# Merging two instruction blocks of an eight-core image network, with semaphores cleared inside the second attention and exchanges reordered behind shifts

## The chip, the cores and the metric

The kernel runs on all 8 cores of one Trainium2 chip, one image of the batch on each core, and no core talks to another. The time is that of the slowest core, in microseconds. Each core has five engines with queues of their own: PE (TensorE), DVE (VectorE), ACT (ScalarE), POOL (GpSimd) and SP (SyncE, which here only issues transfers). They meet through semaphores: an instruction waits until a semaphore has reached a value.

## The reference

Four layers run on an image x of 96 channels by 32 by 32 pixels. Each is added to its input and reads a group-normalised x:

```python
x = x + _L0_conv_ref(_gn(x), ...)   # attention, 8 heads of 12, over 1024 pixels
x = x + _L1_conv_ref(_gn(x), ...)   # attention whose k and v come from bilinear samples at learned offsets
x = x + _L2_conv_ref(_gn(x), ...)   # RWKV mixing: k, v, r, two scans (forward, backward), 3x3 convolution
x = x + _L3_conv_ref(_gn(x), ...)   # depthwise 13x13 and 3x3 convolutions

def _gn(v, G=32, eps=1e-05):
    g = v.reshape(B_, G, C_ // G, H_, W_)
    m = jnp.mean(g, axis=(2, 3, 4), keepdims=True)
    s = jnp.var(g, axis=(2, 3, 4), keepdims=True)
    return ((g - m) / jnp.sqrt(s + eps)).reshape(v.shape)

# attention, per head:
attn = jax.nn.softmax(jnp.einsum('bhnd,bhmd->bhnm', q, k) * scale, axis=-1)
out = jnp.einsum('bhnm,bhmd->bhnd', attn, v)

# mixing, the forward of its two scans over the 1024 pixels:
p = jnp.maximum(pp, u + kt)                       # running maximum: the first scan
y = (exp(pp - p) * aa + exp(u + kt - p) * vt) / (exp(pp - p) * bb + exp(u + kt - p))
```

## The kernel before

x stays in SBUF as 96 partitions by 1024 pixels through all four layers. The stages are first attention (l0), sampling (samp), second attention (l1), mixing (l2) and depthwise (l3). Each stage returns one function per engine, and `in_one_block` calls these functions one stage after the other inside one block, so that an engine passes from stage to stage as soon as its own waits allow. The program has two such blocks. The first holds l0, samp and l1. Behind it, `semaphores_free` (L1458) has GpSimd clear the semaphores that the three stages used and then holds all engines at a barrier. The second block holds l2 and l3, which use the same semaphore numbers anew and also the memory that the attention buffers gave back.

**Normalisation** (`Norm`, L86 to L120) opens each of the four layers. VectorE takes statistics of x in two halves (L86), aggregates them (L90, L91), PE averages over the groups (L115), VectorE computes minus the variance (L97), ScalarE takes the Sqrt (L120), and VectorE computes the reciprocal (L102) and refines it (L104, L106). Then VectorE writes xhat. Around its one product PE runs matmuls on zeros (`keep_clock`, L156), which only keep it busy: for the third layer four before the product and eight behind it.

**ScalarE's tables.** A function such as Sqrt or Exp needs its table. The compiler puts a table load of its own ahead of the first instruction that uses another table; the kernel does not write it. For the third layer one load stands ahead of the Sqrt (L120), the next ahead of an Exp (L1138).

**Attention.** Two heads form a pair and four pairs are made. PE builds stacks of q and k of a pair (L289), ScalarE or VectorE moves them to SBUF, and SP copies each half of a stack's partitions to the other half of `swapped` (L580, an exchange: four transfers of 256 KB for each pair), so that odd heads can be read from the other rows. The work then runs in steps of one block of 128 queries. In step k PE computes a tile of products for the row maxima (L315), and VectorE reduces them (L482). Behind the eighth step of a head, VectorE has the row maxima of the head (L490), PE turns them (L322), VectorE splits them in two parts (L497, L503), and SP writes them as two further rows of q (L588, the shift, 8 KB). Eleven steps (`LEAD`) behind the maxima PE computes the scores with the shift in them (L339), ScalarE takes the exponentials (L457), and two steps later PE weighs v with them (L351). At a head's end ScalarE reads the sum (L451), VectorE turns it and inverts the denominator (L510, L515), GpSimd divides (L569), and for each pair VectorE turns the result back (L519). A projection (L361) and the additions into x (L544) end the stage.

**SP's order** in an attention is the order of its code: first the exchanges of all four pairs, each as soon as its stack is there, then the shifts of heads 0 to 7, the last two twice.

**Mixing** begins with the normalisation. Then PE computes the product with the weights of k (L1022), and VectorE runs the first scan (L1191), on which f1, the second scan and all further scans depend. GpSimd sets the borders of xhat and of the states (L1747 to L1754) and fills gains (L1303, L1305). SP loads the toeplitz matrices of the last stage (L1737). In the second block ScalarE, GpSimd, PE and SP start behind the barrier and wait only for what their own operands need.

Of the kernel before, what the change touches and what calls it, by code (L numbers as in the profile page):

```python
# [6 lines left out]

# [12 lines left out]
CORES, C, H, W = 8, 96, 32, 32  # L20
# [5 lines left out]
DMA_INC = 16  # L26

HEADS, HEAD_DIM = 8, 12
# [183 lines left out]
def attention(nc, tag, bufs, x, mean, rstd, ident, warm, copies, v_source, v_weights, proj, proj_bias, sems,  # L212
# [4 lines left out]
    with ExitStack() as ctx:  # L217
# [54 lines left out]
        def low_rows(t, h):  # L272
            return (stacks, swapped)[h % 2][t][0:HEAD_ROWS, h // 2, :]
# [275 lines left out]
        def gpsimd(pool):  # L549
            if here:  # L550
                do("gpsimd first", pool)
                for i in range(2):
                    ins = pool.memset(top[i][:, SHIFT_ROWS * CHUNKS:P], 0.0)
                ins.then_inc(S["top_set"], 1)
            do("gpsimd", pool)

            def by_block(tile):
                return tile[:].rearrange("p (b r) -> p b r", r=32)

            if here:  # L560
                for i in range(2):
                    ins = pool.memset(by_block(two_heads[i])[:, :, PAIR_DIM:32], 0.0)
                ins.then_inc(S["pair_set"], 1)
                pool.wait_ge(S["pair_set"], 1)
            for h in range(HEADS):
                if h % 2 == 0 and h >= 4:
                    pool.wait_ge(S["normed"], h // 2 - 1)
                pool.wait_ge(S["inv_done"], h + 1)
                pool.tensor_tensor(by_block(two_heads[h // 2 % 2])[:, :, h % 2 * HEAD_DIM:(h % 2 + 1) * HEAD_DIM],  # L569
                                   by_block(turned[h % 2])[:, :, 0:HEAD_DIM],  # L570
                                   inv[h % 2][:].unsqueeze(2).broadcast_to([P, QUARTER // 32, HEAD_DIM]),
                                   ALU.mult).then_inc(S["divided"], 1)

        def sync(sp):
            do("sync first", sp)
            for pair in range(PAIRS):
                for t in range(2):
                    sp.wait_ge(stack_out[t], outs(pair))
                    for to, of in ((0, HEAD_ROWS), (HEAD_ROWS, 0)):
                        sp.dma_start(swapped[t][to:to + HEAD_ROWS, pair, :].bitcast(F32),  # L580
                                     stacks[t][of:of + HEAD_ROWS, pair, :].bitcast(F32)).then_inc(swap_in[pair], DMA_INC)
            for k in range(STEPS):
                if turn_of_step(k) is None:
                    continue
                h = turn_of_step(k)
                sp.wait_ge(swap_in[h // 2], 4 * DMA_INC)
                sp.wait_ge(S["ring_taken"], turn_item(k) + 1)
                sp.dma_start(high_rows(0, h)[PRODUCT_ROWS:ALL_ROWS].bitcast(F32), shift[h % 2][:].bitcast(F32)).then_inc(shift_in[h % 2], DMA_INC)  # L588
                if shifts_of(h) == 2:
                    sp.dma_start(low_rows(0, h)[PRODUCT_ROWS:ALL_ROWS].bitcast(F32), shift[h % 2][:].bitcast(F32)).then_inc(shift_in[h % 2], DMA_INC)  # L590
            do("sync", sp)

# [361 lines left out]
def rwkv(nc, tag, bufs, x, mean, rstd, norm, next_norm, x_ready, weights, const, eps, warm, cols, set_states, states, sems, prefetch):  # L954


    with ExitStack() as ctx:
# [58 lines left out]
        def tensor(pe):  # L1016
# [14 lines left out]

            norm.tensor(pe, regions[3][0:C, 0, 0:2], regions[3][:, 1, :])
            pe.wait_ge(S["xhat_ready"], 1)
# [75 lines left out]
        def scalar(act):  # L1109
# [21 lines left out]
            def take_conv(i):  # L1131
# [3 lines left out]
                               scale=cols["bn_scale"]).then_inc(S["conv_out"], 1)  # L1135

            norm.scalar(act)
            act.activation(std[0:C, 0:1], cols["u"], ACT.Exp).then_inc(S["table_loaded"], 1)  # L1138
# [161 lines left out]

        def gpsimd(pool):
            set_states(pool)
            pool.memset(all_ones[:], 1.0).then_inc(S["gains_set"], 1)  # L1303
# [3 lines left out]

        def sync(sp):
            prefetch(sp)

# [134 lines left out]
def program(nc, t, out, scratch):  # L1445
    with ExitStack() as ctx:
# [11 lines left out]

        def semaphores_free():

            nc.clear_and_free_semaphores(in_use)
            nc.all_engine_barrier()
            in_use.clear()

# [237 lines left out]
        def put_taps(sp):  # L1702
# [20 lines left out]
                                sems)  # L1723
        second_heads, _ = attention(nc, "l1", bufs, x, mean, rstd, const["ident"], warm, copies, kv, w1[:, 2], proj[1], cols["b1p"],
                                    sems, made=made, other={"sync": lambda sp: sp.wait_ge(taps_out, DMA_INC),
                                           "tensor before the projection": lambda pe: wait_proj(1, pe)})
        in_one_block(nc, [first_heads, sampling, second_heads])
        semaphores_free()
        attention_ctx.close()

# [14 lines left out]
        def set_states(pool):  # L1745
# [13 lines left out]
        mixing, x_ready, x_taken, h_ready = rwkv(  # L1759
            nc, "l2", mix, x, mean, rstd, mixing_norm, last_norm, None, {**weights, "conv": w2_conv}, const, eps,  # L1760
            warm, cols, set_states, (states_set, 2 + DIRECTIONS), sems, load_toeplitz)
# [4 lines left out]
        def set_rows(pool):  # L1766
# [8 lines left out]
                         const["ident"], warm, toeplitz, toeplitz_in, last_taps, shift[:, 0:1], out, stored, sems)  # L1775
        in_one_block(nc, [mixing, last])

# [86 lines left out]
```

## Time and profile before

| | before |
|---|---|
| timed runs | 383.01 us median of 3, 382.55 to 384.28 |
| profiled execution | 382.32 us, span 380.5 us on its slowest core (core 5) |
| spans of the eight cores | 376.4 to 380.5 us |
| busy: PE / DVE / ACT / POOL | 343.2 / 299.4 / 206.2 / 44.2 us |
| row maxima, L482 (DVE) | 161.9 us in 256 instructions |
| exponentials, L457 (ACT) | 127.3 us in 128 |
| transfers, mean over the span | 45 GB/s, 17.05 MB |

The profile is of one execution, read on core 5 unless another core is named. Starts are microseconds from the first instruction of the core. Idle time in brackets is that of the engine ahead of the instruction, with what ended it. A busy share of PE says little, as its matmuls are pipelined and part of them are on zeros. First attention runs to about 131 us, sampling to 181, second attention to 296, mixing to 352, and the rest is the depthwise stage.

### The profile page before, as it was taken

To read this page: it belongs to the slowest core of one execution; us is meant where nothing else is said; L and a number is where in the kernel's file an instruction comes from. 1 tells how busy PE (TensorE), PEld (TensorE's weight loads), DVE (VectorE), ACT (ScalarE), POOL (GpSimd) and SP (SyncE) were. 2 spreads that over 40 slices of the span, in tenths; PEclk is the share of its full clock that TensorE was granted. 3 is DMA by queue.
4 is the path that set the end of the run, shared out by engine and by line. 5 is a ranking of instruction groups with operands and counts; after the bars stand their busy time and mean duration, and the time that the engine had idled before them with its cause. 6 is when DMAs were issued, how large, how long until landed. Compare 5 with 4: busy or idle time off the path is not lost. (4 is left out here: it accounts for less than half of the span.)

```text
span 380.5 us, 7238 instructions; the slowest of 8 cores (376.4 to 380.5 us)
## 1 busy us (share of the span) xinstructions
PE 343.2 (90%) x2936; PEld 157.9 (42%) x2936; DVE 299.4 (79%) x551; ACT 206.2 (54%) x255; POOL 44.2 (12%) x80
## 2 busy tenths in 40 slices
PE   6999899999989798799999999999988799998993
PEld 2456433333333343365554333333323233335692
DVE  3578899999993457777678999999931599998882
ACT  2344677677768423602444777778776359650420
POOL 6970000000000000063000000000000400000000
PEclk9999999999999999989999999999999699999998
DMA  7199000000001010000592000000000899960001
GB/s 182 38 220 223 1 3 3 1 3 3 2 3 50 0 43 2 1 2 1 143 239 62 3 1 3 3 0 3 3 3 2 81 123 124 124 45 1 2 5 43
DMA packets 42825, 17.05 MB, mean 45 GB/s; under 512 B 38344, under 2 KB 40040, under 8 KB 42792
## 3 DMA queue, kind: packets, MB, share of 16 engines
q1 hardware_dynamic: 42456, 16.32, 26.7%
q8 instruction: 23, 0.38, 0.4%
q10 hardware_dynamic: 336, 0.27, 0.2%
q14 instruction: 10, 0.08, 0.1%
HBM read 6.96 MB, written 0.68 MB: 20 GB/s over the span
## 5 line engine op out<-in xcount | busy, mean ns | idle before, releaser
L482 DVE TENSOR_REDUCE l_maxima<-l_banks 128x1 f32<-128x512 f32 x256 | 161.9, 679 | 12.2 <-PE l_banks L315 10.6
L457 ACT ACTIVATE l_probs<-l_scores 128x1024 f32<-128x1024 f32 x128 | 127.3, 1027 | 43.0 <-PE l_scores L339 43.0
L351 PE MATMUL l_banks<-l_probs,v_ext_sb 128*32 128x256 f32 x1024 | 81.4, 391 | 0.6 <-ACT l_weighed L451 0.3
L339 PE MATMUL l_scores<-q_swapped_sb,k_swapped_sb 64*128 64x512 f32 x138 | 54.1, 454 | 2.9 <-DMA q_swapped_sb<-l_shift 1.6
L315 PE MATMUL l_banks<-k_stack_sb,q_stack_sb 64*128 64x512 f32 x128 | 50.4, 456 | 0.7 <-DVE k_stack_sb L476 0.7
L315 PE MATMUL l_banks<-k_swapped_sb,q_swapped_sb 64*128 64x512 f32 x128 | 50.0, 455 | 0.2
L339 PE MATMUL l_scores<-q_stack_sb,k_stack_sb 64*128 64x512 f32 x118 | 47.4, 458 | 2.4 <-ACT l_probs L457 1.5
L351 PEld LDWEIGHTS l_banks<-l_probs,v_ext_sb 128*32 128x32 f32 x1024 | 20.4, 108 | 42.3 <-ACT l_probs L457 24.0
L339 PEld LDWEIGHTS l_scores<-q_swapped_sb,k_swapped_sb 64*128 64x128 f32 x138 | 21.7, 184 | 29.2 <-issue 20.9
L339 PEld LDWEIGHTS l_scores<-q_stack_sb,k_stack_sb 64*128 64x128 f32 x118 | 18.6, 184 | 30.3 <-issue 15.7
L569 POOL TENSOR_TENSOR two_heads_sb<-l_turned,l_inv 128x96 f32<-128x96 f32 x16 | 5.6, 348 | 213.7 <-DVE l_inv L515 213.7
L510 DVE STREAM_TRANSPOSE l_turned<-l_weighed 128x256 f32<-128x256 f32 x16 | 7.0, 437 | 22.4 <-ACT l_weighed L451 22.4
L315 PEld LDWEIGHTS l_banks<-k_stack_sb,q_stack_sb 64*128 64x128 f32 x128 | 20.1, 184 | 6.9 <-issue 4.3
L315 PEld LDWEIGHTS l_banks<-k_swapped_sb,q_swapped_sb 64*128 64x128 f32 x128 | 20.2, 184 | 2.3 <-issue 1.3
L1048 PE MATMUL l_region<-l_xhat_sb,w_conv_sb 128*96 128x512 f32 x36 | 15.9, 592 | 0.0
L914 DVE TENSOR_TENSOR samp_weighed<-samp_samples,samp_wy 128x576 f32<-128x576 f32 x16 | 11.4, 752 | 4.9 <-PE samp_samples L766 4.8
L931 POOL TENSOR_TENSOR samp_six<-samp_weighed 128x576 f32<-128x576 f32 x7 | 10.7, 1532 | 36.5 <-DVE samp_weighed L914 36.5
L1380 PE MATMUL l_psum<-rows_t_sb,toeplitz_sb 128*32 128x32 f32 x576 | 14.1, 255 | 0.9 <-issue 0.5
L1380 PEld LDWEIGHTS l_psum<-rows_t_sb,toeplitz_sb 128*32 128x32 f32 x576 | 13.7, 134 | 1.7 <-issue 1.7
L1400 DVE SCALAR_TENSOR_TENSOR x_sb<-l_xhat_sb,last_taps_sb,x_sb 96x676 f32<-96x676 f32 (+6 forms) x13 | 12.9, 994 | 0.4
L322 PE MATMUL l_banks<-consts_sb,top_sb 128*128 128x128 f32 x16 | 5.3, 329 | 8.6 <-DVE top_sb L490 8.6
L451 ACT ACTIVATE l_weighed<-l_banks 128x256 f32<-128x256 f32 x16 | 6.2, 385 | 12.5 <-PE l_banks L351 12.5
(269 smaller groups left out, 453.0 us busy)
## 6 DMA issues: line engine op xcount, KB each, us to landing
toeplitz_sb<-taps_rows SPq DMA_DIRECT2D x4, 1152.0 KB, 21.4
q_swapped_sb<-q_stack_sb SPq DMA_DIRECT2D x16, 256.0 KB, 5.3
k_swapped_sb<-k_stack_sb SPq DMA_DIRECT2D x16, 256.0 KB, 5.8
w_conv_sb<-conv SPq DMA_DIRECT2D x1, 432.0 KB, 6.8
x_quads_sb<-xhat_sb SPq DMA_DIRECT2D x4, 96.0 KB
out<-x_sb SPq DMA_DIRECT2D x2, 192.0 KB, 2.2
w_sb<-w SPq DMA_DIRECT2D x2, 144.0 KB, 5.5
proj_sb<-proj SPq DMA_DIRECT2D x16, 18.0 KB
```

The source lines that it names most:

```text
L315: pe.matmul(ring[r % RING][:], rows(0, h)[:, c * P:(c + 1) * P], rows(1, h)[:, half(i)], start=True, stop=True).then_inc(S["ring_filled"], 1)
L339: ins = pe.matmul(scores[u % 2][:, i, :], rows(1, h)[:, c * P:(c + 1) * P], rows(0, h)[:, half(i)], start=True, stop=True)
L351: ins = pe.matmul(pv[32 * j:32 * j + 32, 0:QUARTER], v_ext[:, c, h, :], probs[:, u % PROBS, j * QUARTER:(j + 1) * QUARTER], start=(c == 0) ...
L451: act.activation(weighed[h % 2][:], pv[:, 0:QUARTER], ACT.Copy).then_inc(S["pv_taken"], 1)
L457: act.activation(probs[:, u % PROBS, :], scores[u % 2][:].rearrange("p i n -> p (i n)"), ACT.Exp).then_inc(S["exp_done"], 1)
L482: ins = dve.tensor_reduce(maxima[:, h % 2, c, i:i + 1], ring[r % RING][:], AX.X, ALU.max)
L510: dve.transpose(turned[h % 2][:], weighed[h % 2][:]).then_inc(S["pv_turned"], 1)
L914: dve.tensor_tensor(weighed[t % 2][:, :, two * 2:two * 2 + 2].rearrange("p r g c -> p g r c"), samples[two][:, :, 0:WINDOW * GROUP_DIM].re ...
L931: pool.tensor_tensor(six[i][:], weighed[i][:, 0:WINDOW // 2], weighed[i][:, WINDOW // 2:], ALU.add).then_inc(S["six_done"], 1)
L1048: ins = pe.matmul(ps_conv[0:C, i, :].rearrange("p (y x) -> p y x", x=W), weights["conv"][:, t, :], rows, start=(t == 0), stop=(t == 8), sk ...
L1380: ins = pe.matmul(batch(m)[32 * k:32 * k + 32, cc, :], toeplitz[:, 32 * k + c, s, :], rows_t[:, k, 4 * s:4 * s + H, c], start=(cc == 0 and ...
L1400: dve.scalar_tensor_tensor(out=to, in0=xhat[:, 3 + REACH:3 + H, max(0, dx):W - max(0, -dx)], scalar=last_taps[:, REACH + dx:REACH + dx + 1 ...
```

## The change

All five stages now stand in one block, and the barrier with its clearing is gone from between them. The semaphores of the first two stages are cleared by GpSimd inside the second attention, ahead of the fifth head's division. In place of the barrier, each engine's part of mixing waits for the last addition into x (`x_ready[-1]`): PE ahead of the product of the group average but behind the first four warm-up matmuls, ScalarE ahead of the normalisation, GpSimd ahead of its memsets, SP ahead of the toeplitz transfers; VectorE waits for both halves as in the other layers. In both attentions, SP issues the exchange of pair 0 first, and the exchanges of pairs 1, 2 and 3 behind the shifts of heads 0, 1 and 2.

```diff
@@ attention, gpsimd
                 pool.wait_ge(S["inv_done"], h + 1)
+                if h == HEADS // 2:
+                    do("gpsimd in the fifth head", pool)
                 pool.tensor_tensor(by_block(two_heads[h // 2 % 2])[:, :, h % 2 * HEAD_DIM:(h % 2 + 1) * HEAD_DIM],
@@ attention, sync
-            for pair in range(PAIRS):
+            def exchange(pair):
                 for t in range(2):
                     sp.wait_ge(stack_out[t], outs(pair))
                     for to, of in ((0, HEAD_ROWS), (HEAD_ROWS, 0)):
                         sp.dma_start(...)
+
+            exchange(0)
             for k in range(STEPS):
                 ...
                 if shifts_of(h) == 2:
                     sp.dma_start(...)
+                if h + 1 < PAIRS:
+                    exchange(h + 1)
@@ rwkv, tensor
-            norm.tensor(pe, regions[3][0:C, 0, 0:2], regions[3][:, 1, :])
+            norm.tensor(pe, regions[3][0:C, 0, 0:2], regions[3][:, 1, :], x_ready[-1])
@@ rwkv, scalar
+            act.wait_ge(*x_ready[-1])
             norm.scalar(act)
@@ rwkv, gpsimd and sync
+            pool.wait_ge(*x_ready[-1])
             set_states(pool)
...
+            sp.wait_ge(*x_ready[-1])
             prefetch(sp)
@@ program
-        def semaphores_free():
-
-            nc.clear_and_free_semaphores(in_use)
-            nc.all_engine_barrier()
-            in_use.clear()
+        def release(done_with):
+
+            for sem in done_with:
+                nc.release_semaphore(sem)
+            return sorted(sem.num for sem in done_with)
...
+        of_two_stages = list(in_use)
+
+        def clear_semaphores(pool):
+
+            for k, num in enumerate(released):
+                if k == 0 or released[k - 1] != num - 1:
+                    last = next(n for n in itertools.count(num) if n + 1 not in released)
+                    pool.sem_clear(range(num, last + 1))
...
-        in_one_block(nc, [first_heads, sampling, second_heads])
-        semaphores_free()
+        released = release(of_two_stages)
         attention_ctx.close()
...
-        in_one_block(nc, [mixing, last])
+        in_one_block(nc, [first_heads, sampling, second_heads, mixing, last])
```

The next rows are SP's queue in the first attention before, from the last pair's exchange on. `q_stack` and `k_stack` are the stacks, `swapped` their exchanged copies, `l0_shift` the two parts of the maxima.

```order
L580 DMA q_swapped_sb<-q_stack_sb 64x1024 [waits l0_q_stack_out]
L580 DMA q_swapped_sb<-q_stack_sb 64x1024
L580 DMA k_swapped_sb<-k_stack_sb 64x1024 [waits l0_k_stack_out]
L580 DMA k_swapped_sb<-k_stack_sb 64x1024
L588 DMA q_swapped_sb<-l0_shift0 2x8x128 [waits l0_ring_taken,l0_swap_in0]
L588 DMA q_stack_sb<-l0_shift1 2x8x128 [waits l0_ring_taken,l0_swap_in0]
L588 DMA q_swapped_sb<-l0_shift0 2x8x128 [waits l0_ring_taken,l0_swap_in1]
```

And this is SP's queue now, from the second half of pair 0's exchange on.

```order
L585 DMA k_swapped_sb<-k_stack_sb 64x1024 [waits l0_k_stack_out]
L585 DMA k_swapped_sb<-k_stack_sb 64x1024
L595 DMA q_swapped_sb<-l0_shift0 2x8x128 [waits l0_ring_taken,l0_swap_in0]
L585 DMA q_swapped_sb<-q_stack_sb 64x1024 [waits l0_q_stack_out]
L585 DMA q_swapped_sb<-q_stack_sb 64x1024
L585 DMA k_swapped_sb<-k_stack_sb 64x1024 [waits l0_k_stack_out]
L585 DMA k_swapped_sb<-k_stack_sb 64x1024
L595 DMA q_stack_sb<-l0_shift1 2x8x128 [waits l0_ring_taken,l0_swap_in0]
L585 DMA q_swapped_sb<-q_stack_sb 64x1024 [waits l0_q_stack_out]
```

The first head's shift moved ahead of the exchanges of pairs 1 to 3, of which one now follows each of the first three shifts. The second attention reads the same.

ScalarE's queue before, from the last exponentials of the second attention to the Sqrt of the third normalisation. `l0_gn_var` is the semaphore of the variance, which this program uses under its first name again.

```order
L457 ACTIVATE l1_probs<-l1_scores1 128x1024 [waits l1_pv_done,l1_scores_done]
L451 ACTIVATE l1_weighed1<-l1_banks 128x256 [waits l1_pv_turned,l1_pv_done]
L125 UNCONDITIONAL_BRANCH
L131 UNCONDITIONAL_BRANCH [waits barrier_Pool_Activation_PE_DVE_SP_release]
L120 ACT_TABLE_LOAD
L120 ACTIVATE gn_std_sb<-gn_minus_var_sb,eps_sb 96x1 [waits l0_gn_var]
```

The same place now. `l2_gn_var` is the variance, `l1_added` the additions into x.

```order
L458 ACTIVATE l1_probs<-l1_scores1 128x1024 [waits l1_pv_done,l1_scores_done]
L452 ACTIVATE l1_weighed1<-l1_banks 128x256 [waits l1_pv_turned,l1_pv_done]
L121 ACT_TABLE_LOAD [waits l2_gn_var]
L121 ACTIVATE gn_std_sb<-gn_minus_var_sb,eps_sb 96x1 [waits l1_added]
L1148 ACT_TABLE_LOAD
L1148 ACTIVATE l2_std<-vectors_sb 96x1
```

The branches and the barrier are gone, and of the two waits that the Sqrt has in the code, the one for the variance stands ahead of the table load.

## Rows read from the trace of the kernel before

**Rows 1.** The spans of the cores: us from first to last instruction, mean granted clock.
```profile
core 5: 380.5 us, clock 0.984
```

**Rows 2.** Timeline, core 5, second attention to mixing: start us, us, engine, line, [idle before].
```profile
294.58 1.40 DVE L544 SCALAR_TENSOR_TENSOR x_sb<-l_scores,vectors_sb,x_sb 96x512 f32<-96x512 f32 x2 [0.81 <-PE l_scores L361]
...
297.41 1.28 ACT L120 ACT_TABLE_LOAD   x1 [5.26 <-PEq L1462]
...
297.45 1.28 DVE L86 BATCH_NORM_STATS2 gn_stats_sb<-x_sb 96x6 f32<-96x512 f32 x2 [1.46 <-PEq L1462]
...
300.23 0.29 ACT L120 ACTIVATE gn_std_sb<-gn_minus_var_sb,eps_sb 96x1 f32<-96x1 f32 x1 [1.53 <-DVE gn_minus_var_sb L97]
...
300.54 1.28 ACT L1138 ACT_TABLE_LOAD   x1
300.55 0.16 DVE L102 RECIPROCAL rstd_sb<-gn_std_sb 96x1 f32<-96x1 f32 x1
...
301.07 0.35 POOL L1305 TENSOR_TENSOR l_gamma_s<-consts_sb,vectors_sb 96x96 f32<-96x96 f32 x1
...
301.47 0.81 DVE L1195 TENSOR_SCALAR l_xhat_sb<-x_sb,mean_sb,rstd_sb 96x1024 f32<-96x1024 f32 x1
...
301.83 0.20 ACT L1138 ACTIVATE l_std<-vectors_sb 96x1 f32<-96x1 f32 x1
...
304.97 2.28 DVE L1191 TENSOR_TENSOR_SCAN l_peak_sb<-vectors_sb,l_region 96x1024 f32<-96x1024 f32 x1 [2.57 <-PE l_region L1022]
```

**Rows 3.** Timeline, core 5, first attention to sampling, VectorE.
```profile
129.91 1.41 DVE L544 SCALAR_TENSOR_TENSOR x_sb<-l_scores,vectors_sb,x_sb 96x512 f32<-96x512 f32 x2 [0.81 <-PE l_scores L361]
131.24 1.27 DVE L86 BATCH_NORM_STATS2 gn_stats_sb<-x_sb 96x6 f32<-96x512 f32 x2
...
134.18 0.16 DVE L102 RECIPROCAL rstd_sb<-gn_std_sb 96x1 f32<-96x1 f32 x1
...
134.82 1.00 DVE L832 TENSOR_SCALAR img_rows_sb<-x_sb,mean_sb,rstd_sb 96x512 f32<-96x512 f32 x2
```

**Rows 4.** Instructions of L1461 (durations in ns), and GpSimd's timeline at head 4.
```profile
L1461 POOLq EVENT_SEMAPHORE_RANGE_CLEAR  x1: 615/615/615, 296.5 to 296.5; - x1
...
264.22 0.35 POOL L569 TENSOR_TENSOR two_heads_sb<-l_turned,l_inv 128x96 f32<-128x96 f32 x1 [11.12 <-DVE l_inv L515]
```

**Rows 5.** A window of core 5: PE, PEld, DVE, ACT, POOL busy, PEclk, DMA, GB/s.
```profile
301.00:303.00 2.00, 2.00 (x7) 0.75 (x5) 1.33 (x4) 1.02 (x2) 0.42 (x2) 0.50 1.66 140
```

**Rows 6.** Timelines of cores 7 and 6 (two rows each), statistics and first scan.
```profile
295.90 1.28 DVE L86 BATCH_NORM_STATS2 gn_stats_sb<-x_sb 96x6 f32<-96x512 f32 x2 [1.46 <-PEq L1462]
...
302.79 2.28 DVE L1191 TENSOR_TENSOR_SCAN l_peak_sb<-vectors_sb,l_region 96x1024 f32<-96x1024 f32 x1 [1.94 <-PE l_region L1022]
...
294.77 1.28 DVE L86 BATCH_NORM_STATS2 gn_stats_sb<-x_sb 96x6 f32<-96x512 f32 x2 [1.46 <-PEq L1462]
...
303.38 2.28 DVE L1191 TENSOR_TENSOR_SCAN l_peak_sb<-vectors_sb,l_region 96x1024 f32<-96x1024 f32 x1 [3.66 <-PE l_region L1022]
```

**Rows 7.** Timeline, core 5, first attention, the first head's shift and scores.
```profile
35.19 0.75 SPq L588 DMA_DIRECT2D q_swapped_sb<-l_shift  x1
...
38.83 0.47 PE L339 MATMUL l_scores<-q_swapped_sb,k_swapped_sb 64*128 64x512 f32 x1 [0.84 <-DMA q_swapped_sb<-l_shift]
...
39.37 6.30 DVE L482 TENSOR_REDUCE l_maxima<-l_banks 128x1 f32<-128x512 f32 x10 [0.90 <-PE l_banks L315]
```

**Rows 8.** Timeline, core 5, second attention, the first head's scores.
```profile
203.56 0.46 PE L339 MATMUL l_scores<-q_swapped_sb,k_swapped_sb 64*128 64x512 f32 x1 [0.77 <-DMA q_swapped_sb<-l_shift]
```

**Rows 9.** Timeline, core 5, second attention, the last head's shift and scores.
```profile
279.96 0.61 SPq L590 DMA_DIRECT2D q_swapped_sb<-l_shift  x1
...
281.96 0.47 PE L339 MATMUL l_scores<-q_stack_sb,k_stack_sb 64*128 64x512 f32 x1 [0.44 <-DMA q_swapped_sb<-l_shift]
```

**Rows 10.** Windows, L482 on core 5: DVE busy (count), PEclk, DMA share, GB/s.
```profile
20.00:35.00 15.00, 10.24 (x16) 1.00 1.02 239
36.00:60.00 24.00, 21.23 (x34) 1.00 0.08 17
```

More of the change, by code:

```diff
@@ L6 @@
 from contextlib import ExitStack
+import itertools
 import numpy as np
@@ L1723, in program @@
                                 sems)
-        second_heads, _ = attention(nc, "l1", bufs, x, mean, rstd, const["ident"], warm, copies, kv, w1[:, 2], proj[1], cols["b1p"],
-                                    sems, made=made, other={"sync": lambda sp: sp.wait_ge(taps_out, DMA_INC),
+        of_two_stages = list(in_use)
[4 more added lines that the diff above has]
+                    pool.sem_clear(range(num, last + 1))
+        second_heads, x_ready = attention(nc, "l1", bufs, x, mean, rstd, const["ident"], warm, copies, kv, w1[:, 2], proj[1], cols["b1p"],
+                                    sems, made=made, other={"gpsimd in the fifth head": clear_semaphores, "sync": lambda sp: sp.wait_ge(taps_out, DMA_INC),
                                            "tensor before the projection": lambda pe: wait_proj(1, pe)})
-        in_one_block(nc, [first_heads, sampling, second_heads])
-        semaphores_free()
+        released = release(of_two_stages)
         attention_ctx.close()
@@ L1759, in program @@
         mixing, x_ready, x_taken, h_ready = rwkv(
-            nc, "l2", mix, x, mean, rstd, mixing_norm, last_norm, None, {**weights, "conv": w2_conv}, const, eps,
+            nc, "l2", mix, x, mean, rstd, mixing_norm, last_norm, x_ready, {**weights, "conv": w2_conv}, const, eps,
             warm, cols, set_states, (states_set, 2 + DIRECTIONS), sems, load_toeplitz)
```

## The prediction

> **What bounds the kernel now.** I read the spans of the cores first, then the timeline around the block boundary, then the two places where the shift is waited for, and last the order in which the built program's instructions stand. The slowest core is core 5, with 380.5 us of span in an execution of 382.32 us [rows 1]; the timed median is 383.01 us, 0.69 us above that execution. I form the change in microseconds of core 5's execution and take it off the median.
>
> In both attentions the stretch behind the first head runs on VectorE, whose row maxima stand back to back for ten instructions: what delays its start delays the whole attention. In the boundary between second attention and mixing, and in the mixing stage, the chain of dependent VectorE work sets the time: statistics, group average, standard deviation on ScalarE, xhat, the product of k, and the first scan. So I follow that chain from the last addition into x to the first scan.
>
> **Part 1, the barrier: -1.54 us.** VectorE ends its additions at 294.58 + 1.40 = 295.98 and starts the statistics at 297.45, held 1.46 us by the barrier [rows 2]. At the boundary into sampling, where there is no barrier, the additions end at 129.91 + 1.41 = 131.32 and the statistics start at 131.24, 0.08 us before that end [rows 3]. The new boundary has the same two instructions with a semaphore between them, so the statistics start 1.46 + 0.08 = 1.54 us earlier, at 295.91.
>
> **Part 2, the added waits, and a table load behind one of them: +1.28 us.** ScalarE loads the table of Sqrt for the third normalisation. Before, the load stands right behind the barrier and waits for nothing: it runs at 297.41, while VectorE is at its statistics, and the Sqrt itself waits for the variance until 300.23 [rows 2]. The new code puts a wait for the last addition in front of the wait for the variance. An instruction carries one wait, the other becomes an instruction of its own, and the order of the built program shows which: the wait for the variance stands ahead of the table load, and the Sqrt behind it carries the wait for the addition. So the load cannot start before the variance is there, and all of it falls on the chain. Its size is in the trace twice here, 1.28 us each [rows 2], and nothing on ScalarE or VectorE covers it: the one instruction of VectorE beside it is short, and the reciprocal needs the Sqrt. The bounds are 0, if the sequencer took it otherwise, and 1.28 us plus what surrounds a load. For that the row of the next load is near: it starts at 300.54, 0.02 us behind the end of the Sqrt (300.23 + 0.29), ends at 301.82, and its function starts at 301.83 [rows 2]. I take 1.28.
>
> The Trainium skill (ScalarE: Activation LUTs, What ACT_TABLE_LOAD costs) puts a switch of tables at about 1283 ns of load and about 1380 ns of drain, 2.66 us together. The load's own figure is what the trace has; a drain of that size is not between this load and its function here. By that rule the boundary would cost 1.38 us more than in my sum.
>
> **Part 3, GpSimd beside VectorE: -0.28 us.** From the start of the reciprocal to the start of xhat 301.47 - 300.55 = 0.92 us pass before, while GpSimd is still busy until 301.07 + 0.35 = 301.42 [rows 2]; in the sampling stage, with GpSimd idle, the same stretch takes 134.82 - 134.18 = 0.64 us [rows 3]. GpSimd's work keeps its place behind the addition and ends about 4 us behind the start of the statistics, but the reciprocal now comes 1.28 us later, behind it. Bounds 0 and 0.28; I take 0.28, as both stretches are the same instructions.
>
> **Part 4, PE's clock at the products: 0, between -0.8 and +1.7 us.** From statistics to first scan core 5 takes 304.97 - 297.45 = 7.52 us, core 7 302.79 - 295.90 = 6.89 and core 6 303.38 - 294.77 = 8.61 [rows 2, 6]. These are the shortest and the longest of the eight cores, whose mean is also 7.52. The difference is the clock: on core 5 it stands at 0.50, the lower level (1.2 GHz), from 301 to 303 [rows 5], and PE's warm-up matmuls at half speed hold the product back. The changed kernel issues the first four warm-up matmuls right behind the projection, and PE is then idle until the group average, and again ahead of xhat if the next eight run at full clock. That is less idle in one piece than before and more in two, so I expect the low clock again. With part 2 the chain alone is 6.89 + 1.28 - 0.28 = 7.89 us; with core 5's old loss of 0.63 us (7.52 - 6.89) it is 8.52. I keep that loss unchanged, nearest to core 5's own row. Its ends are no loss at all (-0.63, and 0.15 more if the group average runs at full clock) and core 6's 1.72 us, 1.09 more than I take, or about 1.7 more if all of the k product runs at half clock.
>
> **Part 5, exchanges behind shifts: -0.84 and -0.77 us.** In the first attention SP issues the first head's shift at 35.19, but the first scores matmul starts at 38.83 after 0.84 us of waiting for it, and VectorE then idles 0.90 us at 39.37 before its ten maxima [rows 7]. The second attention has the same wait, 0.77 us, at 203.56 [rows 8]. The shift of 8 KB takes 38.83 - 35.19 = 3.6 us because three pairs' exchanges, 12 transfers of 256 KB, were issued just ahead of it. Where the queue is empty, the last shift is issued at 279.96 and PE goes on at 281.96, 2.0 us later [rows 9]. In the changed order only pair 0's exchange is ahead, and it must have landed anyway, since the shift waits for it. So the shift lands near 37.2, and PE is ready for it at 38.83 - 0.84 = 37.99: the wait goes, with 0.8 us to spare. VectorE ended its previous maxima 0.90 us before 39.37, so nothing else is late and both gains pass on whole: 1.61 us. Bounds: nothing, if the shift is slow for another reason, and 1.61.
>
> What the moved exchanges meet instead: the twelve transfers of an attention go out behind the shifts of heads 0, 1 and 2, four each. The shift queued behind such a four is issued 11 to 12 us later, and the four move 1 MB, which at the 239 GB/s of the busy stretch is 4.4 us [rows 10]. Pair 1 is first read by head 2's scores and head 3's maxima, more than 20 us on. That hides them. VectorE's maxima beside them: 10.24 us for 16 with DMA at 1.02, 21.23 for 34 with DMA at 0.08 [rows 10], 0.640 and 0.624 us. The first are pairs with a gap ahead, the second long runs, so I take 0; the upper end is 2.5% of six times 4.4 us, 0.65 us.
>
> **Part 6, the clearing: 0.** It takes 0.62 us on GpSimd [rows 4] and now stands ahead of head 4's division in the second attention. That instruction sat idle 11.12 us before it came up [rows 4]. The result is first needed with head 5's, a head (some 11 us) later, and the buffer by head 6. If that cover were gone, 0.62 us. The toeplitz transfers move with the boundary and are needed only in the last stage.
>
> **Sum.** -1.54 + 1.28 - 0.28 + 0 - 0.84 - 0.77 = -2.15 us. 382.32 becomes 380.17, and the median 383.01 becomes 380.86: 380.9 us.
>
> **The rivals.**
> - *The clock is full at the products.* For it: the first warm-up now runs at full clock and the longest idle piece is shorter. Against: the clock was low on core 5 with a single idle piece [rows 5]. -0.63 us, 380.2 us.
> - *The clock is low through the products.* For it: two idle pieces instead of one, and core 6 showed it. Against: it was the slowest of eight [rows 6]. +1.1 to +1.7 us, 382.0 to 382.5.
> - *The table load costs its drain too* (the rule named above), or waits longer for its place. Against it is the gap of 0.01 us behind the load in the trace. 380.9 + 1.38 = 382.2 us.
> - *The table load runs early after all*, as before: -1.28 and, with GpSimd beside it again, +0.28: 379.9 us. The order of the built program is against it.
> - *The shift is late for another reason*, and part 5 does nothing: 382.5 us. Against it stands the 2.0 us of the quiet queue.
> - *Slower than before*: the exchanges slow VectorE's maxima, which are the bound where they now run. Six stretches of 4.4 us are 26 us; at 2.15 / 26 = 8% slower maxima the gain is gone, and from about 15% the kernel is 0.5% slower, 384.9 us. The rows allow 2.5%.
>
> **How the numbers follow.** Forecast 0.45, full clock 0.20, low clock 0.16, drain 0.06, early load 0.05, late shift 0.04, slower 0.04. About 0.5%, 1.9 us, is what a measurement of this kernel can tell from no change, so faster means under 381.1 us. The forecast lies just inside: it gives six tenths of its chance to faster, and with the full clock and the early load that makes 0.51. The rest of it, the low clock, the drain and the late shift make 0.43 for no difference, and slower has 0.06. The range, 379.6 to 382.5 us, holds all but the slower case and the far ends; the likeliest case alone spans 380.3 to 381.5.
>
> **What would show it.** At the boundary: statistics right behind the addition; a table load on ScalarE between variance and Sqrt, with about 1.5 us of VectorE waiting for the Sqrt; 0.64 us from reciprocal to xhat; 7.9 us from statistics to scan where the clock is full. In the attentions: no wait of the first scores for the shift, and the maxima running on without the 0.9 us gap. The prediction is wrong if the load stands ahead of the variance, if a new wait on an exchange appears at heads 2 to 7, or if the maxima take more than 0.65 us each in the first four heads.

## The result, and the profile after

Twenty runs of each kernel gave 381.39 us after (379.19 to 401.68) and 382.54 us before (381.42 to 384.86). The ratio is 0.9954, with an interval of 0.9938 to 0.997; it leaves out runs in which a whole die ran slower, such as the one at 401.68. That is 1.76 us off 382.5 us, between 1.15 and 2.4. The two medians as they stand lie 1.15 us apart, at the lower end of that. The forecast was 2.15 us off, 380.9 us. The profiled execution took 381.85 us, and its slowest core is core 4, with a span of 380.1 us.

First the boundary of core 4, from the timeline (columns as in [rows 2]):

```profile
292.67 1.40 DVE L545 SCALAR_TENSOR_TENSOR x_sb<-l_scores,vectors_sb,x_sb 96x512 f32<-96x512 f32 x2 [0.81 <-PE l_scores L362]
292.76 0.81 PE L157 MATMUL l_region<-warm_sb 128*128 128x512 bf16 x3 [0.16 <-issue]
294.00 1.27 DVE L87 BATCH_NORM_STATS2 gn_stats_sb<-x_sb 96x6 f32<-96x512 f32 x2
...
295.90 0.30 PE L116 MATMUL l_region<-gn_moments_sb,consts_sb 96*96 96x2 f32 x2 [2.33 <-DVE gn_moments_sb L92]
296.06 2.96 PE L157 MATMUL l_region<-warm_sb 128*128 128x512 bf16 x8
...
296.43 0.21 DVE L98 SCALAR_TENSOR_TENSOR gn_minus_var_sb<-mean_sb,l_region 96x1 f32<-96x1 f32 x1
...
296.72 1.28 ACT L121 ACT_TABLE_LOAD   x1 [6.48 <-DVE gn_minus_var_sb L98]
...
298.02 0.29 ACT L121 ACTIVATE gn_std_sb<-gn_minus_var_sb,eps_sb 96x1 f32<-96x1 f32 x1
298.33 1.28 ACT L1148 ACT_TABLE_LOAD   x1
298.34 0.16 DVE L103 RECIPROCAL rstd_sb<-gn_std_sb 96x1 f32<-96x1 f32 x1 [1.46 <-ACT gn_std_sb L121]
...
298.98 0.81 DVE L1205 TENSOR_SCALAR l_xhat_sb<-x_sb,mean_sb,rstd_sb 96x1024 f32<-96x1024 f32 x1
...
299.84 4.64 PE L1031 MATMUL l_region<-l_xhat_sb,w_sb 128*96 128x512 f32 x6 [0.81 <-DVE l_xhat_sb L1205]
303.61 2.28 DVE L1201 TENSOR_TENSOR_SCAN l_peak_sb<-vectors_sb,l_region 96x1024 f32<-96x1024 f32 x1 [3.70 <-PE l_region L1031]
```

The reader is to see four things. The 1.46 us that VectorE idled at the barrier in [rows 2] are gone: the additions end at 294.07 and the statistics start at 294.00. The table load of Sqrt waits for the variance (`gn_minus_var_sb`), and VectorE waits 1.46 us for the Sqrt. From the reciprocal to xhat 298.98 - 298.34 = 0.64 us pass. And from the product of k to the first scan 303.61 - 299.84 = 3.77 us pass, where core 5 before had a wait of 2.57 us for it and core 7 one of 1.94 [rows 2, 6]; here it is 3.70.

The last point is the clock. These are the warm-up matmuls and the windows of core 2, one of the cores with the same 9.61 us from statistics to scan (columns as in [rows 2] and [rows 5]):

```profile
295.74 2.65 PE L157 MATMUL l_region<-warm_sb 128*128 128x512 bf16 x8
...
295.00:297.00 2.00, 1.42 (x8) 0.77 (x9) 0.97 (x5) 0.61 (x1) 1.94 (x8) 0.93 0.32 44
297.00:299.00 2.00, 1.39 (x4) 0.21 (x2) 0.88 (x4) 1.97 (x3) 0.82 (x6) 0.50 0.96 123
299.00:301.00 2.00, 1.48 (x2) 0.68 (x3) 0.58 (x2) 0.48 (x2) 0.00 (x0) 0.50 0.77 108
301.00:303.00 2.00, 2.00 (x3) 0.57 (x2) 0.00 (x0) 0.00 (x0) 0.00 (x0) 0.50 1.24 179
```

The granted clock is still full when the eight warm-up matmuls begin and falls while they run, as the mean of 0.93 in the first window says. From 297 on it is 0.50, the level of 1.2 GHz, for the rest of them and for the product up to the first scan, which starts at 303.28.

Then the first attention of core 4, beside [rows 7]:

```profile
33.82 0.76 SPq L595 DMA_DIRECT2D q_swapped_sb<-l_shift  x1
...
34.62 1.14 SPq L585 DMA_DIRECT2D q_swapped_sb<-q_stack_sb  x2
...
36.53 0.50 PE L340 MATMUL l_scores<-q_swapped_sb,k_swapped_sb 64*128 64x512 f32 x1
```

The scores start 2.71 us behind the shift's issue instead of 3.64, and the bracket with the wait for the shift is gone. Over the whole execution the maxima read so in the page's list of the costliest groups, first before, then after:

```profile
L482 DVE TENSOR_REDUCE l_maxima<-l_banks 128x1 f32<-128x512 f32 x256 | 161.9, 679 | 12.2 <-PE l_banks L315 10.6
L483 DVE TENSOR_REDUCE l_maxima<-l_banks 128x1 f32<-128x512 f32 x256 | 161.9, 679 | 10.6 <-PE l_banks L316 8.9
```

Busy time is 161.9 us, to the tenth what it was before; the idle time ahead of them fell from 12.2 to 10.6 us.

The stretch from the start of the statistics to the start of the first scan is what most experiments are read by. Its values on cores 0 to 7, in us, from the timelines:

| kernel | cores 0 to 7 | mean |
|---|---|---|
| before | 6.89 7.77 8.40 6.89 7.18 7.52 8.61 6.89 | 7.52 |
| after | 9.62 9.62 9.61 8.96 9.61 8.68 9.61 9.61 | 9.42 |

### The profile page after: what moved, and what is told of

Same layout as the page of the kernel before. It is cut to its first block, busy times and chain, and to the rows that moved or that the text cites. A ratio compares the mean times of both kernels' runs of the same rounds, so it can differ in the third digit from the quotient of the medians.

```text
span 380.1 us, 7211 instructions; the slowest of 8 cores (374.8 to 380.1 us)
## 1 busy us (share of the span) xinstructions
PE 342.7 (90%) x2930; PEld 158.2 (42%) x2936; DVE 298.9 (79%) x551; ACT 206.0 (54%) x255; POOL 44.2 (12%) x80
## 4 chain that ended last, share of the span: by engine, by line
DVE 49%; PE 40%; issue 4%; ACT 4%; DMA 2%; SPq 0%; POOL 0%; DVEq 0%; ACTq 0%
DVE l_maxima L483 28%; PE l_scores L340 6%; PE l_banks L352 5%; PE l_scores L290 5%; PE l_psum L1392 4%; PE l_banks L316 3%; PE samp_samples L775 2%; PE samp_samples L704 2%; PE samp_kv_ps L752 2%; PE l_banks L205 2%; DVE l_turned L511 2%; PE l_banks L323 1%; DVE l_peak_sb L1201 1%; DVE gn_stats_sb L87 1%; PE l_banks L157 1%
## 5 line engine op out<-in xcount | busy, mean ns | idle before, releaser
L483 DVE TENSOR_REDUCE l_maxima<-l_banks 128x1 f32<-128x512 f32 x256 | 161.9, 679 | 10.6 <-PE l_banks L316 8.9
```

What stands on the lines that cost most here:

```text
L483: ins = dve.tensor_reduce(maxima[:, h % 2, c, i:i + 1], ring[r % RING][:], AX.X, ALU.max)
```

## The experiments

Each ratio below is to the kernel before, timed beside it on the same chip.

**Exchanges in the old order.** The kernel after, with one part taken back:

```diff
-            exchange(0)
+            for pair in range(PAIRS):
+                exchange(pair)
...
-                if h + 1 < PAIRS:
-                    exchange(h + 1)
```

> The changed kernel with one part taken back: SP issues the exchanges of all four pairs ahead of the first shift again, in both attentions. Theory (the new order of the exchanges is worth the wait of the first scores, 0.84 and 0.77 us): 1.6 us slower than the changed kernel, so about 0.999 to 1.000 of the kernel before; the wait for the shift ahead of the first scores and VectorE's idle 0.9 us ahead of its ten maxima are there again in both attentions. Rival (the gain of the order is given back by slower maxima in the first four heads): within 0.3 us of the changed kernel, 0.995 of the kernel before, and the maxima beside the exchanges shorter than 0.627 us each.

Measured: 381.27 us, 0.9979 (0.9958 to 0.9999). The profile of its core 4:

```profile
34.93 0.75 SPq L596 DMA_DIRECT2D q_swapped_sb<-l_shift  x1
...
38.95 0.46 PE L340 MATMUL l_scores<-q_swapped_sb,k_swapped_sb 64*128 64x512 f32 x1 [1.24 <-DMA q_swapped_sb<-l_shift]
...
39.49 5.70 DVE L483 TENSOR_REDUCE l_maxima<-l_banks 128x1 f32<-128x512 f32 x9 [1.29 <-PE l_banks L316]
```

Wait and gap are back, on all eight cores and in both attentions; on core 4 the scores start 4.02 us behind the issue. The time is about 1 us above that of the kernel after, less than the 1.6 expected, but the intervals overlap, and the boundary was milder here (8.64 us from statistics to scan on the mean of the cores, against 9.42). The rival's 0.995 lies just outside the interval. Read the other way, this kernel is the merging of the blocks alone: 0.8 us off (0 to 1.6), where the prediction's parts 1 to 4 make 0.54.

**Exchanges behind the shifts, barrier kept.** The same edit the other way round, on the kernel before.

> The kernel before, barrier kept, with only the exchanges of pairs 1 to 3 put behind the shifts of heads 0 to 2. Theory: 1.6 us faster than before, ratio 0.996, as the boundary is untouched; from statistics to first scan about 7.5 us as before on the mean of the cores. Rival (the order is worth nothing and the whole gain of the change came from the boundary): ratio 1.000.

Measured: 380.30 us, 0.995 (0.9933 to 0.9967), 1.9 us off; statistics to scan 7.69 us on the mean. So this half of the change alone gives as much as the whole change. The two halves, 0.8 and 1.9 us, make 2.7 where the whole gave 1.76; the intervals are wide enough for that, and the chain at the boundary is another in each of the three kernels (8.64, 7.69 and 9.42 us).

**The table load ahead of the variance.** The kernel after, without one wait:

```diff
-            act.wait_ge(*x_ready[-1])
             norm.scalar(act)
```

> The changed kernel without ScalarE's own wait for the last addition (the variance, for which it waits anyway, is computed from that addition). Theory: the table load of Sqrt has no wait ahead of it and runs under the additions or the statistics; VectorE's wait for the Sqrt falls from 1.46 to about 0.5 us, and the kernel is 1.28 us faster than the changed one, less up to 0.28 us where GpSimd's fills lie beside VectorE's refinement again: ratio to the kernel before 0.992 to 0.993. If PE's clock also stays up because xhat comes 1 us sooner, up to 1.7 us more. Rival (the chain is held by PE's clock at the products, not by the load): statistics to first scan stays at 9 us or more, ratio 0.995.

Measured: 378.79 us, 0.991 (0.9893 to 0.9927). The Sqrt starts 2.68 us behind the statistics on seven cores instead of 4.02, which is 1.34 us, and 7.40 us to the scan on six, 7.63 and 8.61 on the others. The mean of 7.58 is 1.84 below that after: 1.34 from the load, and the other 0.5 is put down to a clock that is up again earlier. VectorE's wait for the Sqrt is gone, where 0.5 us of it had been expected.

**Both idle pieces of PE covered.** The kernel after with more matmuls on zeros:

```diff
-WARM_NORM = ((9, 8), (7, 8), (4, 8), (4, 8))
+WARM_NORM = ((9, 8), (7, 8), (14, 16), (4, 8))
```

> The changed kernel with 14 matmuls on zeros instead of 4 ahead of the product of the group average, and 16 instead of 8 behind it, which cover the two idle pieces of PE (2.33 us ahead of the group average, about 2 us ahead of xhat). Theory (the low clock at the products comes from these idle pieces and costs 1.7 us on six of eight cores): the granted clock stays at 1.00 through the products, statistics to first scan is 7.9 us instead of 9.6 on all cores, ratio to the kernel before 0.991. Rival (the clock falls there for another reason, or the extra matmuls hold up the group average or the product by what they save): 9.0 us or more from statistics to scan, ratio 0.995 or higher.

Measured: 378.84 us, 0.9914 (0.9896 to 0.9931), and 7.84 or 7.85 us on all eight cores. The windows of its core 2:

```profile
295.00:297.00 2.00, 1.83 (x11) 0.84 (x10) 0.88 (x5) 0.70 (x1) 1.94 (x9) 1.00 0.33 44
297.00:299.00 2.00, 2.00 (x11) 0.82 (x9) 0.97 (x4) 1.97 (x3) 0.73 (x4) 1.00 0.89 111
299.00:301.00 2.00, 1.83 (x6) 0.73 (x5) 0.49 (x2) 0.40 (x2) 0.00 (x0) 1.00 0.95 127
```

The clock stays at 1.00, on every core through the whole stretch, and the chain is what the prediction's part 4 worked out for a full clock, 7.89 us, to 0.04. What the low clock cost the kernel after is therefore 9.42 - 7.85 = 1.57 us on the mean.

**Only the first piece, only the second piece.** The same line with (14, 8) and with (4, 16), and the kernel after once more beside them.

> The changed kernel with only the first idle piece of PE covered: 14 matmuls on zeros ahead of the group average, 8 behind it as they were. If the idle 2.33 us ahead of the group average brings the clock down: granted clock 1.00 through the products, statistics to scan 7.85 us. If the second piece (2.2 us between the last of the eight and the product) is enough by itself: low clock in or behind it, 8 to 9.6 us. Both pieces needed together: 7.9 us here and with the second alone.

> The changed kernel with only the second idle piece of PE covered: 4 matmuls on zeros ahead of the group average as they were, 16 behind it. If the first piece brings the clock down, it comes down here as well, during the sixteen, which then take up to twice as long and hold the product back: 9 us or more from statistics to scan. If the second piece does it: 7.85 us.

> The changed kernel itself beside the others of this call, as the measure for them: ratio 0.995 to 0.996 of the kernel before, statistics to first scan 8.7 to 9.6 us on the cores.

Measured: (14, 8) 380.61 us, 0.994 (0.9916 to 0.9965), mean chain 8.88 us with 7.85 to 9.40 on the cores; (4, 16) 380.97 us, 0.9954 (0.9936 to 0.9972), mean 9.41 with 7.84 to 10.37; the kernel after 381.13 us, 0.9945 (0.9921 to 0.9968), mean 8.89 with 8.00 to 9.61, a little wider at the lower end than expected. First (14, 8), then (4, 16), both core 2:

```profile
297.00:299.00 2.00, 0.42 (x2) 0.00 (x0) 1.09 (x4) 1.97 (x3) 0.61 (x3) 1.00 1.09 149
299.00:301.00 2.00, 1.70 (x3) 0.69 (x4) 0.36 (x2) 0.28 (x2) 0.00 (x0) 0.66 0.97 128
```

```profile
293.00:295.00 2.00, 0.23 (x2) 0.26 (x3) 1.55 (x4) 0.00 (x0) 1.94 (x2) 0.72 0.04 7
295.00:297.00 2.00, 2.00 (x7) 0.79 (x7) 0.57 (x3) 1.27 (x1) 1.94 (x11) 0.50 0.73 74
297.00:299.00 2.00, 2.00 (x6) 0.73 (x5) 1.46 (x5) 1.79 (x4) 0.01 (x1) 0.50 1.07 154
299.00:301.00 2.00, 2.00 (x7) 0.72 (x6) 0.00 (x0) 0.00 (x0) 0.00 (x0) 0.58 1.44 161
```

With the first piece covered, the second one still brings the clock down, just as the product begins. With the second covered, the first one brings it down: the third column from the right, the granted clock, has 0.72 and then 0.50. The timelines of core 2 have PE's idle time in the brackets, 1.89 us ahead of the product with (14, 8) and 2.33 us ahead of the group average with (4, 16), and the fillers of the latter:

```profile
299.31 2.60 PE L1031 MATMUL l_region<-l_xhat_sb,w_sb 128*96 128x512 f32 x3 [1.89 <-DVE l_xhat_sb L1205]
```

```profile
294.77 0.45 PE L116 MATMUL l_region<-gn_moments_sb,consts_sb 96*96 96x2 f32 x2 [2.33 <-DVE gn_moments_sb L92]
295.08 6.16 PE L157 MATMUL l_region<-warm_sb 128*128 128x512 bf16 x15
```

Fifteen fillers take 6.16 us, and the sixteen at this speed now stand in front of the product, which starts 8.43 us behind the statistics instead of 5.85. Neither alone gained anything; both together gave 1.5 us. The theory of one guilty piece falls: on seven of eight cores each is enough by itself. Core 4 with (14, 8) and core 3 with (4, 16) kept the full clock, 7.85 and 7.84 us, so neither is certain to bring it down.

**Table load and both pieces.** The edit of the table load and (14, 11) together.

> The changed kernel with both edits: ScalarE without its own wait for the last addition, and 14 and 11 matmuls on zeros around the product of the group average (11 fill the 2.4 us until xhat, which now comes 1.3 us sooner). Theory (load and clock are two separate terms that add): statistics to first scan 6.5 us on all cores (7.85 less 1.34), about 3 us less than the changed kernel's 9.6; ratio to the kernel before 0.987 to 0.988. Rival (the two cover the same stretch, since the earlier xhat already shortened PE's idle piece): no better than either alone, 7.4 us and 0.991.

Measured: 378.09 us, 0.9874 (0.9841 to 0.9906): 4.8 us below before, and the best version of this study. Statistics to scan take 6.49 to 6.51 us on all cores. Core 4:

```profile
290.70 1.28 ACT L121 ACT_TABLE_LOAD   x1
293.11 1.41 DVE L545 SCALAR_TENSOR_TENSOR x_sb<-l_scores,vectors_sb,x_sb 96x512 f32<-96x512 f32 x2 [0.81 <-PE l_scores L362]
...
297.11 0.29 ACT L121 ACTIVATE gn_std_sb<-gn_minus_var_sb,eps_sb 96x1 f32<-96x1 f32 x1 [5.13 <-DVE gn_minus_var_sb L98]
...
297.44 0.16 DVE L103 RECIPROCAL rstd_sb<-gn_std_sb 96x1 f32<-96x1 f32 x1
...
297.64 0.21 DVE L105 SCALAR_TENSOR_TENSOR gn_square_sb<-rstd_sb,gn_minus_half_sb 96x1 f32<-96x1 f32 x1
...
297.88 0.16 DVE L107 SCALAR_TENSOR_TENSOR rstd_sb<-gn_square_sb,rstd_sb 96x1 f32<-96x1 f32 x1
297.93 0.35 POOL L1315 TENSOR_TENSOR l_gamma_g<-consts_sb,vectors_sb 96x96 f32<-96x96 f32 x1
298.08 0.81 DVE L1204 TENSOR_SCALAR l_xhat_sb<-x_sb,mean_sb,rstd_sb 96x1024 f32<-96x1024 f32 x1
298.23 0.86 POOL L1315 TENSOR_TENSOR l_gamma_s<-consts_sb,vectors_sb 96x96 f32<-96x96 f32 x1
```

The load stands ahead of the additions, and VectorE no longer waits for the Sqrt. Load and clock are separate terms that add: with the clock up in both, 7.85 - 6.50 = 1.35 us is the load alone, its 1.28 us and hardly anything around it.

**The clearing eight times.**

```diff
+                    for _ in range(8):
-                    pool.sem_clear(range(num, last + 1))
+                        pool.sem_clear(range(num, last + 1))
```

> The changed kernel with the clearing of the semaphores written eight times in a row at its place ahead of the fifth head's division (the further seven clear what is already clear). Theory (GpSimd waits 11 us for each head's division and its result is needed a head later): seven times 0.46 us more on GpSimd, 3.2 us, all hidden; the ratio to the kernel before stays at 0.995 and VectorE's next use of the pair's result starts without a wait for GpSimd. Rival (the division is awaited soon, so the clearing is on the path): up to 3.2 us slower, ratio 1.002 to 1.003.

Measured: 381.05 us, 0.9929 (0.991 to 0.9948), on GpSimd of its slowest core, core 3:

```profile
L1744 POOLq EVENT_SEMAPHORE_RANGE_CLEAR  x8: 454/454/460, 262.3 to 265.7; - x8
...
266.24 0.35 POOL L572 TENSOR_TENSOR two_heads_sb<-l_turned,l_inv 128x96 f32<-128x96 f32 x1 [15.00 <-issue]
273.54 0.35 POOL L572 TENSOR_TENSOR two_heads_sb<-l_turned,l_inv 128x96 f32<-128x96 f32 x1 [6.95 <-DVE l_inv L516]
274.53 0.43 DVE L520 STREAM_TRANSPOSE l_out_pairs<-two_heads_sb 128x256 f32<-128x256 f32 x1
```

The division starts 3.9 us behind the first clear, and nobody is late for it: the next one still waits 6.95 us for its operand, and L520 starts with no wait for it. Not slower, as expected: even eight clears are hidden, so one is.

**Barrier kept, more fillers.** The second experiment (exchanges behind shifts, barrier kept) with (8, 13) fillers.

> The kernel before, barrier kept, with the exchanges behind the shifts and with 8 and 13 matmuls on zeros instead of 4 and 8 around the product of the group average. Theory (the barrier costs its 1.5 us, and the early table load is what it gives back): statistics to first scan 6.9 us where the clock is up, no barrier removed, so about 2.0 us slower than the merged kernel with table and matmuls mended (1.54 for the barrier and 6.89 - 6.50 = 0.39 for GpSimd beside VectorE): ratio 0.992 to 0.993. If PE's idle piece in the barrier itself brings the clock down, as no matmul can stand there, the statistics to scan are longer on some cores, 7 to 9 us, and the ratio is 0.995, as with the exchanges alone.

Measured: 382.01 us, 0.996 (0.9945 to 0.9975), no faster than without the fillers; statistics to scan 8.23 to 9.27 us, mean 8.83. Core 2:

```profile
295.71 1.28 DVE L86 BATCH_NORM_STATS2 gn_stats_sb<-x_sb 96x6 f32<-96x512 f32 x2 [1.46 <-PEq L1466]
296.10 3.19 PE L156 MATMUL l_region<-warm_sb 128*128 128x512 bf16 x7 [3.31 <-PEq L1466]
...
299.08 0.37 PE L115 MATMUL l_region<-gn_moments_sb,consts_sb 96*96 96x2 f32 x2
...
295.00:297.00 2.00, 0.91 (x3) 0.49 (x5) 1.28 (x2) 1.28 (x1) 1.27 (x2) 0.50 0.00 0
```

The last row is a window with the granted clock. The 6.9 us did not come; the other case of the expectation did, with a low clock, 8.2 to 9.3 us and a ratio near 0.995. PE idles 3.31 us around the barrier, its clock goes to 0.50, and the eight fillers behind it take twice their time: the group average is computed 3.37 us behind the statistics instead of 1.83. Here the added fillers did not bring the clock back in time and were in the way: the mean chain is 8.83 us, where the same kernel with four and eight had 7.69.

## Why the prediction was right, and where a step failed

The direction and the size came out: 2.15 us forecast, 1.76 measured (1.15 to 2.4). The terms one by one:

- **Part 1, the barrier.** 1.46 us of idle gone and 0.07 of overlap: the 1.54 stand, to 0.01.
- **Part 2, the table load.** The load stands behind the variance as the order of the built program said, and costs 1.34 us (4.02 against 2.68 to the Sqrt) for the 1.28 in the sum. The rival with a drain of 1.38 us falls: 296.72 + 1.28 = 298.00 and the Sqrt starts at 298.02. The rule of the Trainium skill (ScalarE: Activation LUTs, What ACT_TABLE_LOAD costs), 2.66 us for a switch, does not hold for this path; its 1283 ns for the load itself do.
- **Part 3, GpSimd beside VectorE.** The 0.28 us came, but the reason was too wide. In the best version GpSimd's memsets and the start of `l_gamma_g` lie beside the refinement and it still takes 0.64 us. In the kernel before, the lines between those of [rows 2] in the timeline of core 5 are these:

```profile
300.75 0.39 DVE L104 SCALAR_TENSOR_TENSOR gn_square_sb<-rstd_sb,gn_minus_half_sb 96x1 f32<-96x1 f32 x1
300.76 0.35 POOL L1305 TENSOR_TENSOR l_gamma_g<-consts_sb,vectors_sb 96x96 f32<-96x96 f32 x1
...
301.17 0.27 DVE L106 SCALAR_TENSOR_TENSOR rstd_sb<-gn_square_sb,rstd_sb 96x1 f32<-96x1 f32 x1
```

  L104 takes 0.39 us and L106 0.27 beside the two tensor_tensor of L1305, and 0.21 and 0.16 without them. The longer times go with those two instructions and not with the memsets; no run took the two out by themselves. The Trainium skill (SBUF — State Buffer, SBUF: two separate sides) has VectorE and GpSimd share a pair of ports, taken for a whole instruction by a VectorE operation with two SBUF inputs against a GpSimd one that reads SBUF; memsets read nothing, and beside them L105 of the best version keeps its 0.21 us, so the trace agrees. There the loser is GpSimd: `l_gamma_s` takes 0.86 us instead of 0.35 beside xhat.
- **Part 4, the clock: this step failed.** The prediction kept core 5's old loss of 0.63 us and wrote 0. The changed kernel shows 9.42 us for the 8.52 worked out, 8.89 in the repeat: a loss of 1.57 and 1.04 us against the full-clock 7.85. The term was +0.9 and +0.4, not 0; on the slowest core, core 4, it was 9.61 - 8.52 = +1.1. The prediction had argued "less idle in one piece and more in two", and took the row nearest to core 5. What it missed is that on most cores each of the two pieces is enough, and that part 2 lengthens the second one: with the clock full, the product starts 5.85 us behind the statistics with the table load in the chain and 4.50 without it. The rival "the clock is low through the products", with a chance of 0.16, is what seven of the eight cores showed at 8.96 us or more. Its time, 382.0 to 382.5 us, did not come, because part 5 was worth more than the sum had.
- **Part 5, the exchanges: the mechanism held, the size was too small.** 1.61 us forecast; with the barrier kept the change gave 1.9 (1.3 to 2.6). The waits are gone on every core, the scores start 2.7 us behind the shift, as the 37.99 - 35.19 = 2.8 of [rows 7] said. But the prediction read the gap ahead of VectorE's ten maxima on core 5 alone, 0.90 and 0.83 us, and took 0.84 and 0.77 from PE's waits. On cores 0, 2, 4 and 6 it was larger, as on core 2 in the second attention:

```profile
201.37 6.30 DVE L482 TENSOR_REDUCE l_maxima<-l_banks 128x1 f32<-128x512 f32 x10 [1.53 <-PE l_banks L315]
```

  | gap before, us | cores 0 to 7 | mean |
  |---|---|---|
  | first attention | 1.23 0.72 1.22 0.77 1.22 0.90 1.26 0.61 | 0.99 |
  | second attention | 1.50 0.63 1.53 0.77 1.43 0.83 1.34 0.87 | 1.11 |

  That is 2.1 us on the mean of the cores, 0.5 more than in the sum and above its upper bound of 1.61. The maxima stayed at 161.9 us, so the rival in which the exchanges slow them falls: they cost nothing measurable.
- **Part 6, the clearing.** Nothing, also eight times.

Summed with the measured chain and gaps: -1.54 for the barrier, +1.90 for the chain (9.42 - 7.52), -2.10 for the exchanges, together -1.74 us, beside the 1.76 measured. So the forecast came as near as it did partly by luck: the clock term was 0.9 us too small (0.4 in the repeat), the term of the exchanges 0.5 us too small the other way, and both had been read from one core.

The same sum, with each version's own chain, can be held against its time:

| version | summed, us off | measured, us off |
|---|---|---|
| exchanges in the old order | 0.4 | 0.8 |
| exchanges alone, barrier kept | 1.9 | 1.9 |
| table load early | 3.6 | 3.4 |
| (14, 16) | 3.3 | 3.3 |
| (14, 8) | 2.3 | 2.3 |
| (4, 16) | 1.8 | 1.8 |
| the kernel after once more | 2.3 | 2.1 |
| table load early, (14, 11) | 4.7 | 4.8 |
| clearing eight times | 1.6 | 2.7 |
| barrier kept, (8, 13) | 0.8 | 1.5 |

Eight of ten agree to 0.4 us. The last two, timed beside the same runs of the kernel before, came out 1.1 and 0.7 us faster than their sum, each sum outside the measured interval (2.0 to 3.5, and 1.0 to 2.1); why is not shown. Each chain is that of one execution, and where the clock stands at this boundary varies from core to core and from one execution to the next. That is also why the two halves of the change do not add up to the whole: their chains are 8.64 and 7.69 us, not 9.42.

## What to carry to other kernels

An added wait is not free because it is already fulfilled: look at what the compiler puts between the two waits of an instruction, here a table load of 1.28 us. Removing a wait earns its price only if the next idle stretch is looked at too: removing the barrier earned 1.5 us and a longer chain behind it, from the load and the clock, took back 1.1 to 1.9 us, and three small edits, each without effect on the results, then took off 3 us. Fillers that are to keep TensorE's clock up have to cover every idle piece of the stretch; here covering one of two gained nothing. And a term that differs from core to core should be read on all of them: one core gave both the clock and the exchanges too small. Last, a small DMA that is awaited belongs ahead of large ones that are not.

## What the runs showed of the hardware

- The granted clock came down in or behind a single idle piece of 2.33 us of PE on seven cores, (4, 16), and of 1.89 us on seven, (14, 8), and held on one core each. It stayed at 1.00 on all eight where PE was never idle for longer than 0.18 us in the stretch, (14, 16).
- Matmuls on zeros of 128x512 took 3.19 us for seven at the lower level behind the barrier, and 2.97 us for thirteen at the upper. With (4, 16) the product behind such fillers started up to 8.45 us behind the statistics, instead of 5.85.
- Clearing a range of semaphores took 454 to 460 ns inside the block, eight in a row too, and 615 ns at the barrier [rows 4].
- An 8 KB transfer behind three pairs' exchanges led to its matmul 3.35 to 4.29 us after its issue in the kernel before (both attentions, eight cores); with at most its own pair's ahead, 2.71 to 2.74 us, where PE and not the transfer was last.
